# Two-layer graph network on one core: fewer classes' columns and more classes in the routing of messages, buckets read on 128 lanes, 80 of their rows summed earlier

**Trace summary.** One profiled execution on the slowest core, in us unless ns is written; L12 is line 12 of the kernel. 1 busy time (PEld: TensorE's weight loads), 2 busy tenths in 40 slices (PEclk: granted clock), 3 DMA queues, 4 the chain that ended last, 5 costly groups with the idle time before them and its releaser, 6 DMA issues. The chain is left out here.

```text
span 3843.4 us, 72981 instructions
## 1 busy us (share of the span) xinstructions
PE 2326.1 (61%) x25909; PEld 1999.1 (52%) x25909; DVE 2375.6 (62%) x5223; ACT 1353.1 (35%) x2720; POOL 2020.7 (53%) x1792
## 2 busy tenths in 40 slices
PE   6924777777778777777777777777433333333330
PEld 5823666666666666666666666666322223233330
DVE  9964777877777777777778777777422222222224
ACT  7942444444444444444444444444200000000000
POOL 7237777777777777777777777775000000000002
PEclk8656888888888888888888888888766666666665
DMA  7042334444444444344344443443122222222220
GB/s 283 14 124 57 104 118 118 120 121 124 119 119 120 116 119 121 114 119 122 113 126 120 117 119 117 116 119 114 73 107 108 108 108 108 108 108 108 108 96 12
DMA packets 159013, 429.11 MB, mean 112 GB/s; under 512 B 83484, under 2 KB 83484, under 8 KB 139100
## 3 DMA queue, kind: packets, MB, share of 16 engines
q0 software_dynamic: 67888, 194.98, 17.9%
q1 hardware_dynamic: 87716, 223.07, 16.7%
q10 hardware_dynamic: 3004, 5.90, 0.4%
HBM read 287.85 MB, written 135.96 MB: 110 GB/s over the span
## 5 line engine op out<-in xcount | busy, mean ns | idle before, releaser
L652 POOL DMA_INDIRECT slot<-table,gidx x1616 | 1788.3, 1107 | 610.9 <-issue 600.3
L751 PE MATMUL route<-parts,oh_r 128*128 128x148 bf16 x11312 | 823.3, 234 | 3.2 <-DVE parts L1093 3.0
L751 PEld LDWEIGHTS route<-parts,oh_r 128*128 128x128 bf16 x11312 | 775.8, 100 | 83.6 <-issue 60.1
L1411 PE MATMUL acc<-rows,onehot 124*128 124x147 bf16 x2856 | 297.3, 290 | 719.7 <-issue 651.5
L1395 DVE TENSOR_TENSOR onehot<-count,mine 124x7168 bf16<-124x7168 bf16 x51 | 198.5, 3892 | 778.2 <-ACT mine L1376 778.2
L1411 PEld LDWEIGHTS acc<-rows,onehot 124*128 124x128 bf16 x2856 | 291.3, 157 | 725.8 <-issue 725.8
L981 DVE TENSOR_SCALAR oh_r<-iota_r,spot 128x896 bf16<-128x896 f16 x1616 | 614.4, 451 | 59.3 <-PE route L751 59.0
L804 ACT ACTIVATE routed<-route 128x444 bf16<-128x444 f32 (+1 forms) x1010 | 508.8, 514 | 260.4 <-PE route L751 243.2
L1487 POOL TENSOR_TENSOR x_bet<-base,bet 128x2448 f32<-128x2448 f32 x1 | 5.3, 5334 | 1015.8 <-POOLq L1353 1015.8
L767 PE MATMUL pwin<-slot,oh_d 128*128 128x144 bf16 x1616 | 176.6, 285 | 455.1 <-DMA slot<-table,gidx 423.5
L767 PEld LDWEIGHTS pwin<-slot,oh_d 128*128 128x128 bf16 x1616 | 155.0, 157 | 480.2 <-issue 398.6
(11 more groups left out here) (218 smaller groups left out, 3044.6 us busy)
## 6 DMA issues: line engine op xcount, KB each, us to landing
rows<-perm SPq DMA_DIRECT2D x51, 2007.2 KB
oh_t<-dst_row SPq DMA_DIRECT2D x101, 512.0 KB
attr<-in_edge_attr SPq DMA_DIRECT2D x101, 320.0 KB
slot<-table,gidx POOLq DMA_INDIRECT x1616
perm<-zeros SPq DMA_DIRECT2D x53, 388.5 KB
table<-tab SPq DMA_DIRECT2D x3, 676.0 KB, 5.5
weight_t<-weights SPq DMA_DIRECT2D x101, 8.0 KB
perm<-routed,sidx POOLq DMA_INDIRECT x101
```

Of the source, the lines that this page charges most:

```text
L652: e.indirect_dma_start(out=slot[:, s, g, :], out_offset=None, in_=table0, in_offset=bass.IndirectOffsetOnAxis(ap=gidx[:, s, g:g + 1], axis ...
L751: mm = e.matmul(route[:, (NPH * m + phase) % 2, RC * (j - a):RC * (j - a + 1)], oh_r[:, c, slot_of, :], parts[:, s % 2, c, :], start=(c == ...
L1411: mm = e.matmul(acc[:, b % 2, 0:3 * MW], onehot[0:TP, b % 2, :, c], rows[0:TP, b % RS, c, 0:3 * MW], start=(c == 0), stop=(c == COLS - 1))
```

**Starting point.**

| what | value |
|---|---|
| time, median of 3 | 3843.76 us (3837.17 to 3847.71) |
| the profiled execution: time, span | 3845.5 us, 3843.4 us |
| mean granted TensorE clock | 0.777 |
| busy over the span | PE 61%, DVE 62%, ACT 35%, POOL 53% |
| 1500 to 2800 us, inside the tiles: busy | PE 955.60, DVE 973.44, ACT 579.06, POOL 911.82 us; clock 0.85; DMA share 0.40 |
| 2860 to 3800 us, nearly all bucket reads: busy | PE 273.17, DVE 238.80, ACT 29.96, POOL 27.11 us; clock 0.64; DMA share 0.24 |
| from the cast of `count` to the first instruction on `agg` behind the buckets | 2753.10 to 3751.71 us |
| two scatters in a row | start at 1502.25 and 1526.75 us |

**Computes.**

```python
x = _layernorm(x + _L0_gnn_ref(x, edge_index, 6250))   # out[dst] += x[src] * deg_inv[src] * deg_inv[dst]
# layer 1, on that x:
gate = silu(edge_attr @ W1.T + b1) @ W2.T + b2 + sum(emb[z[src]] * (emb[z[dst]] @ adaptW.T))
mj  = node_mult[dst]
msg = gate * h[dst] * (cw(distance) * mj)[:, None]
agg = segment_sum(msg, src) / clip(segment_sum(mj, src), 1e-8)[:, None]
x   = _layernorm(x + layernorm(h + agg) * gamma + beta)
```

**Patch.** Rows are laid out with 8 classes of 2 columns and 5 slots each (`R` from 28 to 40), `CAP` goes from 248 to 240. A bucket is read as slots, not rows, so that its transfer covers 128 lanes in place of 124. The first 80 rows of each bucket (`EARLY`) are read and summed beside the last 51 tiles or so, one bucket per tile (buckets 1 to 50 in order, then bucket 0), and stored in `early_sums`; the bucket loop reads the other 160 rows, and adds the early sum. The spare rows shrink to 4 times 128, and the check of the input asks in addition that the early rows are complete when they are read.

```diff
-CC = 4
+CC = 2
 CLASSES = G // CC
-S = 7
+S = 5
 R = CLASSES * S
-CAP = 248
-CLEAR = 200
-CLEAR_EDGE = 152
-TP = CAP // 2
+CAP = 240
+CLEAR = 192
+CLEAR_EDGE = 144
+EARLY = 80
+ECOLS = EARLY * R // P
+COLS = (CAP - EARLY) * R // P
+EARLY_FROM = NT - NB - 4
...
+                    def early_out(i, s):          # SyncE
+                        e.wait_ge(emade, 2 * visit(i, s) + 2)
+                        e.dma_start(early_sums[:, bass.ds(visited(i, s) * MW, MW)], epart[:, :]).then_inc(eout, 16)
...
+                    def early_rows(i, s):         # SyncE
...
+                            e.wait_ge(esummed, v)
+                        e.dma_start(erows[:, :, :].rearrange("p a c -> p (a c)"),
+                                    slots[bass.ds(visited(i, s) * (R * CAP), R * EARLY), :].rearrange(
+                                        "(p a) c -> p (a c)", p=P)).then_inc(erows_in, 16)
-                        over_tiles(e, NT, U, (index, 0), (load, 4), (rows, 4), (weigh, 4))
+                        over_tiles(e, NT, U, (index, 0), (load, 4), (rows, 4), (weigh, 4),
+                                   (early_out, 7, EARLY_FROM), (early_rows, 5, EARLY_FROM))
...
-                                   (layer1(1), 4), (routes(0), 5), (layer2(1), 4), (rows_of_tile, 4),
+                                   (layer2(0), 4), (pick(1), 4), (layer1(1), 4), (routes(0), 5),
+                                   (early_sum, 6, EARLY_FROM), (layer2(1), 4), (rows_of_tile, 4),
...
+                        e.activation(emine[:, :], erows[:, :, RC - 1], ACT.Copy).then_inc(ecopied, 1)
...
+                        for a in range(0, ECOLS, G):      # VectorE
+                            b = min(a + G, ECOLS)
+                            oh = e.tensor_tensor(eoh[:, :, a:b], number[:, :, 0:b - a], bc_mid(emine[:, a:b], P),
+                                                 ALU.is_equal)
...
-            COLS = 2 * R
...
-                            e.dma_start(rows[0:TP, b % RS].rearrange("p a c -> p (a c)"),
-                                        perm[CAP * b:CAP * (b + 1), :].rearrange("(p a) c -> p (a c)", p=TP)
-                                        ).then_inc(rows_in[b % RS], 16)
+                            e.dma_start(rows[:, b % RS].rearrange("p a c -> p (a c)"),
+                                        slots[R * (CAP * b + EARLY):R * CAP * (b + 1), :].rearrange(
+                                            "(p a) c -> p (a c)", p=P)).then_inc(rows_in[b % RS], 16)
...
-                        e.tensor_reduce(agg[:, b, :], three[:, b % 3].rearrange("p (k c) -> p c k", c=MW), AX.X,
+                        e.tensor_reduce(most[:, b % 2, :], three[:, b % 3].rearrange("p (k c) -> p c k", c=MW), AX.X,
                                         ALU.add).then_inc(added, 1)
+                        e.wait_ge(added, b + 1)
+                        e.tensor_tensor(agg[:, b, :], most[:, b % 2, :], early[:, b, :], ALU.add)
```

More of the change, by code:

```diff
@@ L42 @@
 ROW = R * RC
-CAP = 248
-CLEAR = 200
-CLEAR_EDGE = 152
-TP = CAP // 2
+CAP = 240
[4 more added lines that the diff above has]
+COLS = (CAP - EARLY) * R // P
 ROW_SHARE = float(-(-65536 // S))
+EARLY_FROM = NT - NB - 4
 SPARE = NB * CAP
-PERM = SPARE + NT * P
+SPARES = 4
+PERM = SPARE + SPARES * P
 EX = EM + 3 * C // 2
@@ L80, in over_tiles, with unrolled, looped @@
 def over_tiles(e, n, slots, *steps):
[L85 to L99, removed]
+    steps = [(step, lag, begin[0] if begin else 0) for step, lag, *begin in steps]
+    first = slots + n % slots + (slots if max(lag for _, lag, _ in steps) > n % slots else 0)
+    assert all(lag <= first - slots for _, lag, _ in steps)
+    late = [lag + begin for _, lag, begin in steps if begin]
+    def unrolled(times):
+        for t in times:
+            for step, lag, begin in steps:
+                if begin <= t - lag < n:
+                    step(*divmod(t - lag, slots))
+    def looped(a, b, with_late):
+        with e.Fori(a, b) as turn:
+            for k in range(slots):
+                for step, lag, begin in steps:
+                    if with_late or not begin:
+                        ahead, s = divmod(n % slots + k - lag, slots)
+                        step(turn + ahead if ahead else turn, s)
+    a, b = first // slots, n // slots
+    unrolled(range(first))
+    if late:
+        until, again = (min(late) - n % slots) // slots, -(-(max(late) - n % slots) // slots)
+        looped(a, until, False)
+        unrolled(range(until * slots + n % slots, again * slots + n % slots))
+        looped(again, b, True)
+    else:
+        looped(a, b, False)
+    unrolled(range(n, n + max(lag for _, lag, _ in steps)))
 def since(i, s, n):
@@ L120, in build @@
     far_rows = nc.dram_tensor("far_rows", (NODE_ROWS, TW), F32).ap()
-    perm = nc.dram_tensor("perm", (PERM, ROW), BF16).ap()
+    slots = nc.dram_tensor("slots", (PERM * R, RC), BF16).ap()
+    early_sums = nc.dram_tensor("early_sums", (P, NB * MW), F32).ap()
+    perm = slots.rearrange("(r j) c -> r (j c)", j=R)
     ctx = ExitStack()
@@ L213, in build @@
             spare_g = sb("spare_g", [P, 1], F32, ph)
+            spare_i = sb("spare_i", [P, 1], I32, ph)
             at_row = sb("at_row", [P, NB + 1], F32, ph)
@@ L219, in build @@
             over16 = sb("over16", [P, 1], BF16, ph)
+            since_due = sb("since_due", [P, NB], F32, ph)
+            short = sb("short", [P, NB], F32, ph)
+            shorts = sb("shorts", [P, 1], F32, ph)
             ok = sb("ok", [P, 4], F32, ph)
@@ L263, in _ @@
                     for first in cleared:
-                        e.dma_start(perm[first:first + CAP - CLEAR, :].rearrange("a c -> (a c)").rearrange(
-                            "(p c) -> p c", p=P), zeros[:, :]).then_inc(filled, 16)
+                        e.dma_start(slots[R * first:R * (first + CAP - CLEAR), :].rearrange("(p a) c -> p (a c)", p=P),
+                                    zeros[:, :]).then_inc(filled, 16)
                     e.wait_ge(types_got, 16 * NP2)
@@ L354, in _ @@
                         e.transpose(turned_f[:, k, 0:NT], of[0:NT, :], ident[0:NT, 0:NT]).then_inc(rows_turned, 1)
-                    e.wait_ge(bad_ok, 1)
+                    e.wait_ge(bad_ok, 2)
                     e.matmul(faults[:, :], ones16[:, :], bad16[:, :], start=True, stop=False)
@@ L380, in _ @@
                            allow_small_or_imprecise_dtypes=True).then_inc(io, 1)
-                    e.iota(spare_g[:, :], [[0, 1]], base=SPARE, channel_multiplier=P,
+                    e.iota(spare_i[:, :], [[0, 1]], base=0, channel_multiplier=P,
                            allow_small_or_imprecise_dtypes=True).then_inc(io, 1)
-                    e.wait_ge(io, 6)
+                    e.iota(since_due[:, 0:1], [[0, 1]], base=-(EARLY_FROM + NB - 3), channel_multiplier=1,
+                           allow_small_or_imprecise_dtypes=True).then_inc(io, 1)
+                    e.iota(since_due[:, 1:NB], [[-1, NB - 1]], base=-(EARLY_FROM - 2), channel_multiplier=1,
+                           allow_small_or_imprecise_dtypes=True).then_inc(io, 1)
+                    e.wait_ge(io, 8)
                     e.wait_ge(chunked, 2)
@@ L500, in _ @@
                     done(e.tensor_copy(rstart[0:NT, NB:NB + 1], run_r[0:NT, NB - 1:NB]))
-                    done(e.tensor_scalar(over16[0:NT, :], run_r[0:NT, NB - 1:NB], float(P), None, ALU.is_gt))
                     done(e.tensor_copy(rstart16[0:NT, :], rstart[0:NT, 0:NB]))
                     e.wait_ge(cum_ok, 1)
-                    e.wait_ge(io, 6)
+                    e.wait_ge(io, 8)
                     done(e.tensor_tensor(first_b[0:NT, :], first_b[0:NT, :], cum[0:NT], ALU.add))
                     done(e.tensor_tensor(at_row[0:NT, 0:NB], first_b[0:NT, :], rstart[0:NT, 0:NB], ALU.subtract))
+                    done(e.tensor_scalar(spare_i[:, :], spare_i[:, :], SPARES * P - 1, None, ALU.bitwise_and))
+                    done(e.tensor_scalar(spare_g[:, :], spare_i[:, :], float(SPARE), None, ALU.add))
                     done(e.tensor_tensor(at_row[0:NT, NB:NB + 1], spare_g[0:NT, :], rstart[0:NT, NB:NB + 1],
@@ L512, in _ @@
                     e.nop().then_inc(rows_set, 1)
+                    done(e.tensor_scalar(short[0:NT, :], cum[0:NT], float(EARLY), None, ALU.is_lt))
+                    done(e.scalar_tensor_tensor(short[0:NT, :], since_due[0:NT, :], 0.0, short[0:NT, :], ALU.is_ge,
+                                                ALU.mult))
+                    done(e.tensor_reduce(shorts[0:NT, :], short[0:NT, :], AX.X, ALU.max))
+                    e.scalar_tensor_tensor(over16[0:NT, :], run_r[0:NT, NB - 1:NB], float(P), shorts[0:NT, :],
+                                           ALU.is_gt, ALU.add).then_inc(bad_ok, 1)
                     done(e.tensor_reduce(ok[:, 0:1], all_rows, AX.X, ALU.max))
@@ L559, in build @@
             step_at = sb("step_at", [NB + 1, P], F32, ph)
+            erows = sb("erows", [P, ECOLS, RC], BF16, ph)
```

(116 more changed lines are left out.)

12 lines of the change are left out of this document (7 added, 5 removed).

**Effect.** Faster: a run takes 12.5% less time than it did.

The changed kernel takes 3363.07 us (3353.05 to 3380.63, 8 runs) where the kernel before takes 3845.73 us: a ratio of 0.8751, 95% interval 0.8731 to 0.8771, that is 483 us less. The forecast was 3200 us with a range of 3110 to 3290, so the direction was right and the time lies 73 us above the range.

The account below looks back on a forecast made before the run. The prediction took the bucket loop as bound by its reads and the tile stage as paced by GpSimd's gathers. 3844 - 718 (loop) + 80 (75 early sums and larger scatter, 5 larger clears) = 3206, rounded to 3200 us, range 3110 to 3290.

Parts of the forecast that it names:

- only about four of sixteen DMA engines busy: Bucket loop: 124-lane reads seem to use about four of sixteen engines at 108 GB/s; 128 lanes should reach about 400 GB/s.
- The size of the loop's gain: Bucket loop: 5.2 us per bucket, 280 us with the start, where the stage took 998: minus 718 us.
- the price of the early sums beside the tiles: Tile stage: early sums in 51 tiles and the larger scatter together cost plus 75 us.
- the right pieces: Tile stage: early read issued only after the previous early sum; ScalarE waits for it in order; inside the plus 75 us.
- fewer route matmuls and smaller `oh_r` buy next to nothing: Tile stage: GpSimd sets the pace, TensorE waits for gathers, so 32 fewer route matmuls and cheaper `oh_r` gain almost nothing.
- The rival named for the slow side: Bucket loop: reads still use four engines, 17.5 us per bucket saves about 100 us; kernel about 3890 us; chance of slower 0.02.
- Its price for the early work: Tile stage, in the slow-side rival: early work costing 3 us in each of 51 tiles takes back 150 us.

**Why the kernel became 483 us faster, and not the 640 us that were forecast.**

**The main cause is the number of lanes over which a bucket is read.** Before, a bucket of 248 rows was read as 2 rows on each of 124 lanes, now as slots on all 128. The forecast read the gain from the waits and the DMA share: the bucket loop was bound by its reads, those kept only about four of sixteen DMA engines busy, and 128 lanes would free the rest. That was right. With the old layout and only the buckets enlarged from 248 to 256 rows, so that 128 lanes take part, the kernel took 3173.87 us in place of 3854.54 in the same session, 681 us less. The DMA share in the loop rose from 0.25 to 0.90 and the rate from 107 to 349 GB/s. The Trainium skill, page "DMA: Bandwidth & Descriptors", section "Why a DMA increments its semaphore by 16 and not by 1", says that a transfer is spread over the largest number of engines up to 16 that divides the sizes of both sides' slowest dimension. By that rule 124 lanes give 4 engines and 128 lanes 16; the trace agrees with its shares of 0.25 and 0.90.

**The size of the loop's gain was nearly right.** Forecast were 280 us for the loop at 5.2 us per bucket and 400 GB/s; it measured 300.3 us, 5.64 us per bucket at 336 GB/s. That is 20 us of the 163 us by which the forecast was too low.

**The step that failed is the price of the early sums beside the tiles.** The early sums read and sum 80 rows of one bucket beside each of the last 51 tiles or so. The forecast gave them, with the larger scatters, 75 us for all tiles, about 1.5 us each. The time from the first to the last scatter grew by 236 us: 14 with 128 lanes alone, then 95 less by the new layout, then 317 more by the early sums, 6.0 us in each late tile. This one stage holds nearly the whole miss, 161 us more than forecast. The forecast had named the right pieces, that an early read is issued only after the early sum before it, and that ScalarE waits for it in its own order, but did not lay them end to end. Read (6.3 us from issue to use), one-hots (2.2 us), the rest of ScalarE's and VectorE's fixed order, the routes, and the next sum form a ring: each waits for the one before it, and the next read for the sum, since there is one buffer. One round takes 28.6 us where a tile without early sums, paced by GpSimd's gathers, takes 22.6. A second buffer for the early rows, with nothing else taken away, brought the kernel from 3363 to 3264 us and a late tile from 28.6 to 26.4 us; loading the gather indices one tile earlier, which removes only GpSimd's waits for them, brought it to 3333 us, and GpSimd's wait of some 5 us per tile only moved to its scatter. So the ring costs about 100 us, part of it seen as starved gathers.

**Of what remains with two buffers, the one-hots make 65 us and the bytes next to nothing.** With two buffers and only one of 25 columns of the one-hots renewed the kernel took 3199 us. The one-hots sit in VectorE's order, and they also lengthen gathers: one that started under them took 2.70 us in place of 0.94 to 0.96. Which of the two costs the 65 us is not shown; GpSimd waited about 3 us per tile for ScalarE anyway, which speaks for VectorE's order. The Trainium skill, page "SBUF — State Buffer", section "SBUF: two separate sides", says that a VectorE operation with two SBUF inputs and a GpSimd instruction that reads SBUF take a shared pair of ports by turns, each for a whole instruction; the 2.70 us beside 2.22 us of one-hots agree with it, though no run here separates the port from other causes. With 38 KB read in place of 947 the kernel took 3256 us, against 3264. About 2.5 us per late tile remain, as much as the single buffer makes, and were not taken apart: how they divide between TensorE's 25 matmuls, the small steps of ScalarE and VectorE and the fixed order of all three stays open.

**What the early sums bring does not pay for them.** Without them the loop takes 399.2 us in place of 300.3 (99 us more), and the tiles take 317 us less; the kernel takes 3160 us in place of 3363. The forecast booked only the short loop as a gain and never asked what the loop would cost with all its rows: at 128 lanes a bucket of 240 rows needs 7.55 us, so that the 80 early rows were worth 1.9 us per bucket, against 6 us per late tile.

**The forecast that fewer route matmuls and smaller `oh_r` buy next to nothing was wrong by about 95 us.** Here the kernel did better than forecast. Between the kernel with the lanes alone and the changed kernel without early sums the tiles fell from 2343 to 2248 us. GpSimd sets the pace in both, as the forecast said, but its gathers became shorter, 1027 ns in place of 1109. The forecast knew that gathers run long beside the one-hot `oh_d` and did not ask it of `oh_r`, the one-hot of the routes, which shrank from 896 to 640 elements: gathers that lay mostly beside it, four or five in each tile, took 1167 ns with 896 elements and 963 with 640, and this makes 0.83 of the 1.3 us that a tile's gathers became shorter. The rest was not traced to one operation. The loop takes 74 us of this back, since its rows are larger (2.84 MB per bucket in place of 2.12), so the layout as a whole gives only 13 us (3173.87 against 3160.40).

The rival named for the slow side, four engines for the reads even after the change, did not come about. Its price for the early work, 3 us in each of 51 tiles, was nearer to the measured 6.0 than the forecast's own 1.5.

**What to carry to other kernels.**

When a loop waits for a large read while the DMA engines are a quarter busy, look at the number of lanes first: here 4 more lanes gave 681 us. Before work is moved out of a stage that is about to become faster, price it at the new speed: the 0.95 MB of early rows would be 8.9 us per bucket at the old 107 GB/s (an estimate), more than the 6 us that they cost in a tile, but at the new speed they were worth 1.9 us. And lay out the chain of one round of the moved work through its buffers and each engine's fixed order; one buffer between a sum, a read and two in-order engines made a ring longer than the tile, though every engine had idle time. An in-order queue that waits for such work holds up whatever stands behind it, here the indices of the gathers.

**What the runs showed of the hardware that was not expected.**

- The length of an indirect gather on GpSimd depends on VectorE's work beside it: 0.94 us alone, 2.70 us under 2.22 us of bf16 one-hots. It does not go by the time of that work alone: beside `oh_r` of 896 elements (451 ns each) gathers took 1167 ns on the mean, beside 640 elements (about 394 ns each) 963 ns. Over all gathers the mean went from 1109 to 1027 ns, and the tile stage became about 95 us shorter.
- Reads of buckets into 128 lanes ran at 336, 349 and 376 GB/s with 1.89, 2.12 and 2.84 MB each.
- TensorE's granted clock in the bucket loop was 0.64 in the kernel before and 0.89 with 128 lanes alone, with the same 56 matmuls per bucket, where its idle time between buckets fell from 14 us to about 2 us.
